# Attention maxima: score banks of four heads by one key tile instead of two heads by two key tiles, and bank 11 ahead of the output projection

### Which function is being tuned?

```python
B, S, D, H, HD = 8, 256, 128, 16, 8
q = (x @ Wq + bq).reshape(b, s, H, HD).transpose(0, 2, 1, 3)
k = (x @ Wk).reshape(b, s, H, HD).transpose(0, 2, 1, 3)
v = (x @ Wv).reshape(b, s, H, HD).transpose(0, 2, 1, 3)
scores = einsum('bhqd,bhkd->bhqk', q, k) / sqrt(HD)
scores = scores - slopes[None, :, None, None] * positions
scores = where(causal, scores, -1e9)
attn = softmax(scores, axis=-1)          # subtracts the maximum of each row
out = einsum('bhqk,bhkd->bhqd', attn, v)
x = layernorm(x + out @ Wo + bo)
...                                      # the feed-forward rounds
```

### What was edited?

Banks 1 and 2 of a group become the second query tile against the first key tile, and against the second key tile, for all four heads. Only the bank on the diagonal needs the mask, so a batch has eight mask matmuls of 512 columns instead of four of 512 and eight of 256. A bank off the diagonal opens with its score matmul. `m_neg` gets a third slot, and `split_m` first joins the second and third with a minimum. Bank 11 moves ahead of the output projection of the batch before.

```diff
-NBANK = 3 * U
+NPART = 3
+NBANK = NPART * U
-        m_neg = sba("m_neg", [P, TB, H])
+        m_neg = sba("m_neg", [P, NPART, H])
+        m_joined = sem("m_joined")
             def maxima(b, k):
-                u, part = divmod(k, 3)
+                u, part = divmod(k, NPART)
                 dve.wait_ge(s_done, NBANK * b + k + 1)
                 if k == 0:
                     wait(dve, m_lo, b)
-                if part == 0:
-                    dst, heads = m_neg[:, 0, HU * u:HU * u + HU], HU
-                else:
-                    h0 = HU * u + 2 * (part - 1)
-                    dst, heads = m_neg[:, 1, h0:h0 + 2], 2
-                dve.tensor_reduce(dst, max_bank[k % 2].rearrange("p (h k) -> p h k", h=heads), AX.X, ALU.max, negate=True).then_inc(max_done, 1)
+                dve.tensor_reduce(m_neg[:, part, HU * u:HU * u + HU], max_bank[k % 2].rearrange("p (h k) -> p h k", h=HU), AX.X, ALU.max, negate=True).then_inc(max_done, 1)
 
             def split_m(b):
                 dve.wait_ge(max_done, NBANK * (b + 1))
+                dve.tensor_tensor(m_neg[:, 1, :], m_neg[:, 1, :], m_neg[:, 2, :], ALU.min).then_inc(m_joined, 1)
                 wait(dve, mT_done, b)
+                dve.wait_ge(m_joined, b + 1)
                 hi, lo = (m_split[:].rearrange("p t (u c j) -> p t u c j", c=2, j=HU)[:, :, :, c, :] for c in range(2))
-                m = m_neg[:].rearrange("p t (u j) -> p t u j", j=HU)
+                m = m_neg[:, 0:TB, :].rearrange("p t (u j) -> p t u j", j=HU)
                 dve.tensor_copy(hi, m).then_inc(m_hi, 1)
@@ scores_for_max(b, k)
-                if part == 0:
-                    first, heads, width, q0 = HU * u, HU, P, 0
-                else:
-                    first, heads, width, q0 = HU * u + 2 * (part - 1), 2, S, P
-                pe.matmul(bank.rearrange("p (h k) -> p h k", h=heads)[:, :, width - P:width], ident_bf[:], causal_bf[:, 0:heads, :],
-                          start=True, stop=False, skip_group_check=True)
-                pe.matmul(bank.rearrange("p (h k) -> p h k", h=heads), q_st[p][0:ROWS_MAX, u, q0:q0 + P], k_st[p][0:ROWS_MAX, first:first + heads, 0:width],
-                          start=False, stop=True, skip_group_check=True).then_inc(s_done, 1)
+                q0, k0 = (0, 0) if part == 0 else (P, P * (part - 1))
+                diagonal = q0 == k0
+                if diagonal:
+                    pe.matmul(bank, ident_bf[:], causal_bf[:].rearrange("p n k -> p (n k)"), start=True, stop=False, skip_group_check=True)
+                pe.matmul(bank.rearrange("p (h k) -> p h k", h=HU), q_st[p][0:ROWS_MAX, u, q0:q0 + P], k_st[p][0:ROWS_MAX, HU * u:HU * u + HU, k0:k0 + P],
+                          start=not diagonal, stop=True, skip_group_check=True).then_inc(s_done, 1)
@@ batch, on TensorE
                 product_with_v(b, p, 1)
-                maxima(10)
+                maxima(10, 11)
                 if not first:
                     project(b - 1)
-                maxima(11)
                 scores_for_exp(b, 3)
```

### What does the profiler show before the change?

The page is one execution under the profiler, slowest core; times in us unless marked ns, Lnnn a source line. Parts: engine busy times, 40 slices in busy tenths (PEclk is TensorE's granted clock), DMA queues, the critical chain, the costliest instruction groups (busy, mean ns, idle before and its releaser), DMA issues.

```text
span 323.6 us, 6326 instructions
## 1 busy us (share of the span) xinstructions
PE 299.5 (93%) x2224; PEld 237.9 (74%) x2240; DVE 230.0 (71%) x534; ACT 146.9 (45%) x297; POOL 168.2 (52%) x251
## 2 busy tenths in 40 slices
PE   7999899999989999999989999999999999999860
PEld 3867557576667666677788888888888888888650
DVE  4567766878787877859676496684966759677775
ACT  3633364544646555568433433635335352254200
POOL 4950165854536445474362574716546274583754
PEclk9999999999999999999999999999999999999995
DMA  6767594041323110000514050240603205042111
GB/s 187 232 204 235 172 354 141 3 131 32 105 28 93 55 48 7 2 5 5 194 47 151 2 192 4 59 140 4 195 2 110 87 4 195 2 148 81 34 32 32
DMA packets 27540, 30.38 MB, mean 94 GB/s; under 512 B 3026, under 2 KB 18998, under 8 KB 27510
## 3 DMA queue, kind: packets, MB, share of 16 engines
q1 hardware_dynamic: 27012, 29.75, 29.1%
q10 hardware_dynamic: 498, 0.23, 0.3%
HBM read 22.27 MB, written 7.50 MB: 92 GB/s over the span
## 4 chain that ended last, share of the span: by engine, by line
PE 67%; DVE 11%; issue 9%; POOL 8%; ACT 2%; DMA 1%; POOLq 0%; ACTq 0%; DVEq 0%
PE banks L1316 19%; PE banks L1363 11%; PE banks L1246 7%; POOL silu_w L610 5%; PE banks L1273 4%; PE banks L1244 4%; PE banks L1255 4%; DVE m_neg L854 3%; PE banks L1259 2%; PE banks L1299 2%; PE banks L1217 2%; PE banks L1277 2%; PE banks L1203 1%; DMA w_in<-in_L_attn_Wq_dram 1%; PE banks L1186 1%
## 5 line engine op out<-in xcount | busy, mean ns | idle before, releaser
L1316 PE MATMUL banks<-f_hi,up_gate 128*128 128x512 f32 x256 | 97.1, 417 | 2.5 <-DVE hid_w L1043 2.0
L854 DVE TENSOR_REDUCE m_neg<-banks 128x2 f32<-128x512 f32 (+1 forms) x96 | 64.5, 687 | 25.6 <-PE banks L1246 24.5
L610 POOL TENSOR_TENSOR silu_w<-silu,wb_sb 128x512 f32<-128x512 f32 x48 | 62.3, 1311 | 20.7 <-ACT silu L763 15.7
L763 ACT ACTIVATE silu<-banks,gate_b 128x512 f32<-128x512 f32 x64 | 43.6, 684 | 46.3 <-PE banks L1316 29.7
L669 ACT ACTIVATE probs<-banks 128x1024 f32<-128x1024 f32 x64 | 48.4, 808 | 34.2 <-PE banks L1255 34.2
L1043 DVE SCALAR_TENSOR_TENSOR hid_w<-banks,b_cols,silu_w 128x512 f32<-128x512 f32 x48 | 35.8, 746 | 36.2 <-POOL silu_w L610 34.0
L1316 PEld LDWEIGHTS banks<-f_hi,up_gate 128*128 128x128 f32 x256 | 48.2, 188 | 13.0 <-DVE hid_w L1043 4.2
L1363 PEld LDWEIGHTS banks<-down_w,hid_w 128*128 128x128 f32 x384 | 50.1, 191 | 5.7 <-DVE hid_w L1043 1.7
L1363 PE MATMUL banks<-down_w,hid_w 128*128 128x128 f32 x384 | 50.8, 275 | 1.3 <-DVE hid_w L1043 1.3
L1316 PE MATMUL banks<-f_lo,up_gate 128*128 128x512 f32 x128 | 50.0, 391 | 0.0
L540 POOL TENSOR_TENSOR step<-step 1x1 f32<-1x1 f32 x64 | 11.7, 183 | 67.6 <-ACT probs L669 67.6
(11 more groups left out here) (175 smaller groups left out, 477.4 us busy)
## 6 DMA issues: line engine op xcount, KB each, us to landing
wb_sb<-w_rows SPq DMA_DIRECT2D x48, 256.0 KB, 4.5
q_st<-qk_rows SPq DMA_DIRECT2D x8, 384.0 KB
k_st<-qk_rows SPq DMA_DIRECT2D x32, 96.0 KB
x_sb<-in_L_attn_x_dram SPq DMA_DIRECT2D x4, 256.0 KB, 4.2
qk_rows<-qk_parts SPq DMA_DIRECT2D x2, 512.0 KB, 3.2
qk_rows<-qk_parts SPq DMA_DIRECT2D x1, 1024.0 KB, 4.6
qk_rows<-xb_sb SPq DMA_DIRECT2D x1, 1024.0 KB, 4.8
qk_rows<-x SPq DMA_DIRECT2D x1, 1024.0 KB, 5.2
```

Of the source, the lines that this page charges most:

```text
L610: pool.tensor_tensor(silu_w[e % 2][:], silu[e % 2][:], wb_sb[s % 2][:, e, :], ALU.mult).then_inc(silu_w_done, 1)
L763: act.activation(silu[u % 2][:], gate_bank[u % 2], ACT.Silu, bias=gate_b[:, weights_of(u):weights_of(u) + 1]).then_inc(silu_done, 1)
L854: dve.tensor_reduce(dst, max_bank[k % 2].rearrange("p (h k) -> p h k", h=heads), AX.X, ALU.max, negate=True).then_inc(max_done, 1)
L1316: last = pe.matmul(bank, w, f[s % NF][:], start=(k == 0), stop=(k == 2))
```

### What were the times without the change?

| what | before |
|---|---|
| median of three runs | 326.01 us (325.94 to 326.34) |
| profiled execution | 325.63 us, span in the trace 323.6 us, granted clock 0.99 |
| TensorE matmul (PE) busy | 299.5 us, 93% |
| VectorE (DVE) busy | 230.0 us, 71% |
| ScalarE (ACT) busy | 146.9 us, 45% |
| GpSimd (POOL) busy | 168.2 us, 52% |
| chain of waits by engine | PE 67%, DVE 11%, issue 9%, POOL 8% |
| L1246, score matmuls for the maxima | x96, 45.8 us |
| L1244, mask matmuls | x83 recorded, 25.5 us |
| L854, reduces on DVE | x96, 64.5 us, mean 687 ns |

### What was predicted before the run?

TensorE was taken to set the pace through most of a batch, VectorE at its end. At most 0.6 us gained, less 0.2 to 0.3 us in the first batch, gave 325.8 us, 8 in 10 between 324.5 and 327.3 us.

### Did it help?

Run time went up by 0.83%.

The changed kernel takes 328.55 us (median of 6 runs, 328.37 to 329.95) beside 326.14 us for the kernel before on the same chip (325.86 to 326.9 us in 6 runs). The ratio is 1.0083, with a 95% interval of 1.0072 to 1.0094: slower by 2.4 us by the medians. The profiled execution took 328.61 us, with a span of 326.8 us and a granted clock of 0.99, as before.

A forecast was written before the change was run, and what follows sets the result against it.

The forecast's parts named there:

- A group of three banks: TensorE, group of four heads: 0.47 + 2 x 0.36 = 1.19 us before, 2 x 0.47 + 0.25 = 1.19 us after.
- The gain that the sum added for the dropped mask matmuls: TensorE: at most some 0.02 us gained for each of 32 dropped matmuls, 0.6 us in all.
- A bank with no mask: TensorE, between weight loads: 256 mask columns cost 0.11 us, so a bank with none takes about 0.25 us.
- The join and the closed gap: Batch's end, VectorE: joining minimum costs about 0.2 us; earlier bank 10 and no gap between last two reduces gain 0.2 us.
- only the loss: First batch, computed ahead of the loop: the joining minimum's cost without the offsetting gain, 0.2 to 0.3 us lost.
- The way to the slower side that was named: Bank 11 waits for bank 9's reduce before the projection; only the join's 0.2 us in eight batches counts: 327.4 us.

### Why was the prediction wrong?

The prediction was 325.8 us, with a range up to 327.3 us; the kernel took 328.55 us beside 326.14 us before. The main cause, shown by a run: the full masks stand in the third bank of each group, and in three of the four groups nothing absorbs them there. With the two key tiles exchanged, so that the mask comes second and the bank without one third, and nothing else altered, the kernel took 326.29 us, and its ratio to the kernel before has an interval of 0.9998 to 1.0021.

- **A group of three banks was to take 1.19 us on TensorE before and after, so that the masks' new places cost nothing.** This step failed. It summed a group's three banks as if they ran one after the other, but other work stands between them and each position has its own limit. In the trace of one batch, banks 2, 5 and 8 went from 256 to 512 mask columns, and the work behind them came 0.09 to 0.10 us later each time. The banks that lost a mask did not pay it back. Bank 4 is followed by scores that wait for ScalarE's exponentials, and they started no earlier: the weight loads' wait in front of them grew from 0.27 to 0.48 us. Bank 7 is followed by a transposition that waits for VectorE's normalisation, and that wait grew from 0.18 to 0.30 us. The gain that the sum added for the dropped mask matmuls, 0.02 us for each of 32, rested on no row, and no batch became shorter.
- **A bank with no mask was to take about 0.25 us.** This held behind another bank (about 0.23 us for bank 7) and was mis-sized behind a product with V: banks 1 and 10 stand there and took 0.34 us, beside 0.36 us with a mask. A mask matmul had covered the score matmul's weight load of 0.19 to 0.20 us; the mask's own load is 0.10 us. Without the mask, the longer load stands open, and the 0.09 us between the two loads is what the bank takes over 0.25 us. The Trainium skill, page "TensorE: Matmul & The Clock Gate", section "Step-by-step: what each phase is for", says that the next tile's weights load while this tile's matmul runs, if the row groups do not conflict or the load goes to a background buffer. The trace agrees behind a mask matmul, and shows little of it behind the product with V, where the load began only after 0.20 us of idle time, at the product's end; which condition is missing there no run shows.
- **The join and the closed gap were to cancel in seven batches, at 0.2 us each.** The join was on the path, as foretold, but took 0.27 us in these batches. In the first batch, where the code puts one wait less in front of the split, it took 0.21 us; the second wait is a likely cause, not tested. The 0.2 us on the other side came out by luck: 0.1 us was to come from an earlier bank 10 and 0.1 us from the gap, but bank 10 gave 0.02 us, and the two reduces without the gap took 0.19 us less (1.29 us instead of 1.48). Added to the kernel before by itself, the join made it 1.4 us slower. With bank 11 put back behind the projection, the changed kernel took 329.76 us, so the new place is worth 1.2 us to it. Taking the join out of the changed kernel gave 327.0 us.
- **The first batch was to have only the loss, 0.2 to 0.3 us.** This held: from the first mask matmul to the split it took 10.67 us, beside 10.46 us before (22.25 to 32.92 and 21.86 to 32.32 us).
- **The way to the slower side that was named**, bank 11 waiting for the reduce of bank 9, did not happen. Bank 11's weight load stands 0.34 us behind bank 10's. The trace puts 0.15 us of idle time before it down to VectorE's reduce, but bank 2 stands the same 0.34 us behind bank 1, with the same idle time and no engine named (81.10 and 81.44 us, after the change). The 327.4 us given for this way were short of what was measured; worked out by its own terms, eight joins of 0.2 us on 326.01 us, it would be 327.6 us.

For one batch the account closes: 0.28 us from banks 2, 5 and 8, less 0.02 us at bank 10 and 0.19 us from the gap, and 0.27 us from the join, make 0.34 us, the growth from 14.50 to 14.84 us. The parts were not each tried alone on the kernel before, apart from the join, and they do not simply add. Without the join, the later batches stay 0.23 us or more longer than before, because the product with V behind bank 0 then waits 0.44 us for GpSimd's selection of the exponentials, 0.16 us with the join, and takes back most of what the join gave up.

### What carries over to other kernels?

Where work for the next step is threaded between pieces of the present one, equal columns are not equal time: price each piece at its own place, by what stands behind it and what that waits for. Put the longer piece where the next instruction waits for another engine anyway, and the shorter one where the next instruction is free to run. A small matmul that looks like overhead may cover a weight load; before dropping it, look at what would cover the load instead.

### What did the runs show of the hardware?

The time of a small VectorE operation followed the GpSimd work beside it. The operation that adds epsilon to the variances (128 x 2 elements) took 1.98 us in the third of the seven distances of the kernel before and 0.73 us in the later ones. In the changed kernel without its join it took 0.31 us in the third too, where it fell into the end of one GpSimd selection instead of a run of two operations. Rows of the VectorE and GpSimd timelines, first before:

```profile
62.76 1.98 DVE L894 TENSOR_SCALAR var<-mv 128x2 f32<-128x2 f32 x1
...
62.85 0.62 POOL L542 TENSOR_SCALAR_AFFINE_SELECT probs<-probs 128x512 f32<-128x512 f32 x1
63.45 1.26 POOL L554 TENSOR_TENSOR xb_sb<-x_sb,bo_all 128x512 f32<-128x512 f32 x1
```

Then the changed kernel without its join:

```profile
64.36 0.31 DVE L891 TENSOR_SCALAR var<-mv 128x2 f32<-128x2 f32 x1
...
64.02 0.62 POOL L544 TENSOR_SCALAR_AFFINE_SELECT probs<-probs 128x512 f32<-128x512 f32 x1
...
64.76 0.62 POOL L544 TENSOR_SCALAR_AFFINE_SELECT probs<-probs 128x512 f32<-128x512 f32 x1
65.36 1.26 POOL L556 TENSOR_TENSOR xb_sb<-x_sb,bo_all 128x512 f32<-128x512 f32 x1
```

In the first, VectorE's operation ends at 64.74 us, where GpSimd's second one ends (64.71 us), and the next reduce had to wait. In the second it ends at 64.67 us, where the first selection ends (64.64 us). The third distance without the join was 14.79 us, beside 15.89 us with it. The Trainium skill, page "SBUF — State Buffer", section "🔬 SBUF: two separate sides", says that VectorE and GpSimd share a pair of ports that one holds for a whole instruction while the other blocks, if VectorE's operation runs in a two-port mode or has two inputs in SBUF. The common end fits that, but no run here took it apart. The epsilon operation has one tensor as input, and whether it runs in a two-port mode no trace shows. In the first trace it starts 0.09 us ahead of the first of the two GpSimd operations shown and still ends with the second, which a holder of one instruction alone does not explain; spans of GpSimd are rough. A delay ahead of such a meeting can cost nothing, as the join's in that batch when it was added to the kernel before (15.48 us beside 15.50; the operation took 1.70 us there). Missing it gave back 1.1 us at once.
